# Another order of issue for adjacency, x_spans and bias around chunk 1's spread in a graph attention kernel

**Trace summary.** One profiled execution on the slowest core, in us unless ns is written; L12 is line 12 of the kernel. 1 busy time (PEld: TensorE's weight loads), 2 busy tenths in 40 slices (PEclk: granted clock), 3 DMA queues, 4 the chain that ended last, 5 costly groups with the idle time before them and its releaser, 6 DMA issues.

```text
span 109.5 us, 2576 instructions; the slowest of 8 cores (104.7 to 109.5 us)
## 1 busy us (share of the span) xinstructions
PE 100.5 (92%) x948; PEld 33.5 (31%) x948; DVE 94.0 (86%) x133; ACT 88.5 (81%) x169; POOL 61.1 (56%) x103
## 2 busy tenths in 40 slices
PE   5999979929999999999999999999999999999940
PEld 2343633302243322333333223333333233333310
DVE  3499769906288999999999999999999999999282
ACT  0786889943578999999889999999988999999820
POOL 6129669950099901998989999985099400000040
PEclk9999999975599999999999999999999999999998
DMA  2918989888014399986065000000000100000002
GB/s 49 223 50 186 229 278 299 282 216 254 15 49 101 71 323 248 395 260 254 0 152 228 0 0 0 0 6 32 16 0 9 48 0 0 3 6 0 0 0 57
DMA packets 4336, 11.87 MB, mean 108 GB/s; under 512 B 866, under 2 KB 2914, under 8 KB 4322
## 3 DMA queue, kind: packets, MB, share of 16 engines
q1 hardware_dynamic: 3858, 11.40, 34.7%
q10 hardware_dynamic: 464, 0.30, 1.5%
HBM read 10.27 MB, written 0.39 MB: 97 GB/s over the span
## 4 chain that ended last, share of the span: by engine, by line
PE 70%; DMA 16%; ACT 3%; DVE 2%; issue 2%; SPq 2%; ACTq 2%; POOL 2%
PE ring_ps L1047 35%; PE ring_ps L1104 34%; DMA adj_f<-adj_t 7%; DMA other_k<-low 5%; DMA w_sb<-w 4%; ACT probs L692 2%; SPq L428 2%; POOL mask L534 1%; ACTq L704 1%; DVE turned L856 1%; ACTq L706 1%; ACT probs L699 1%; POOL high L515 1%; DVE res L877 0%; PE ring_ps L996 0%
## 5 line engine op out<-in xcount | busy, mean ns | idle before, releaser
L692 ACT ACTIVATE probs<-ring_ps 125x500 f32<-125x500 f32 x142 | 76.0, 585 | 10.0 <-PE ring_ps L1047 6.5
L839 DVE SCALAR_TENSOR_TENSOR ring_ps<-ring_ps,mask 125x1000 f32<-125x1000 f32 x62 | 70.4, 1201 | 7.5 <-PE ring_ps L1047 6.6
L1104 PE MATMUL ring_ps<-probs,feats 125*32 125x256 f32 (+1 forms) x576 | 46.3, 394 | 0.4 <-DVE turned L856 0.2
L1047 PE MATMUL ring_ps<-self_k,other_k 64*125 64x500 f16 (+1 forms) x146 | 31.2, 426 | 0.5 <-DVE ring_ps L839 0.5
L1047 PE MATMUL ring_ps<-self_4k,other_k 64*125 64x500 f16 (+1 forms) x146 | 28.6, 384 | 2.2 <-DMA other_k<-low 1.9
L534 POOL TENSOR_SCALAR mask<-adj_f 125x500 bf16<-125x500 f32 x36 | 21.1, 607 | 7.5 <-DMA adj_f<-adj_t 6.8
L1104 PEld LDWEIGHTS ring_ps<-probs,feats 125*32 125x32 f32 x576 | 11.5, 109 | 26.6 <-issue 14.7
L1047 PEld LDWEIGHTS ring_ps<-self_k,other_k 64*125 64x125 f16 x146 | 9.7, 130 | 30.0 <-DVE ring_ps L839 22.8
L1047 PEld LDWEIGHTS ring_ps<-self_4k,other_k 64*125 64x125 f16 x146 | 10.3, 135 | 4.7 <-ACT probs L692 4.2
L845 DVE SCALAR_TENSOR_TENSOR ring_ps<-ring_ps,mask 125x500 f32<-125x500 f32 x18 | 11.4, 680 | 0.1
L600 POOL TENSOR_TENSOR res<-res,bias_sp 128x128 f32<-128x128 f32 x1 | 0.5, 453 | 19.2 <-DVE res L872 19.2
(11 more groups left out here) (103 smaller groups left out, 64.3 us busy)
## 6 DMA issues: line engine op xcount, KB each, us to landing
adj_f<-adj_t SPq DMA_DIRECT2D x8, 1000.0 KB, 8.8
adj_f<-adj_t SPq DMA_DIRECT2D x1, 750.0 KB, 7.2
x_sp<-x_spans SPq DMA_DIRECT2D x1, 384.0 KB, 12.7
x_sb<-x SPq DMA_DIRECT2D x1, 256.0 KB, 3.4
out<-res SPq DMA_DIRECT2D x2, 128.0 KB, 1.7
adj_f<-adj_t SPq DMA_DIRECT2D x1, 250.0 KB, 5.3
other_k<-high SPq DMA_DIRECT2D x4, 62.5 KB, 3.7
other_k<-low SPq DMA_DIRECT2D x4, 62.5 KB, 3.6
```

Of the source, the lines that this page charges most:

```text
L692: nc.scalar.activation(probs[:, i % RING, hh, :], bank_of(("score", i, hh))[0:P, 0:CN], ACT.Exp, scale=EXP_SCALE).then_inc(exp_made, 1)
L839: ins = nc.vector.scalar_tensor_tensor(both, both, 0.0, mask[:, i // PAIRS, :].unsqueeze(1).to_broadcast([P, 2, CN]), ALU.max, ALU.add)
L1047: ins = mm(bank_of(("score", i, 2 * half + hh))[0:P, part], other_k[rows(hh), m // JT, pr, tile(m % JT)], moving[rows(hh), c, pr, part], s ...
L1104: ins = mm(acc_of(c)[32 * h:32 * h + OC, part], feats[:, m, h, :], probs[:, (PAIRS * u + pr) % RING, hh, part], start=m == 0 and half == 0 ...
```

**Timings so far.**

| what | value |
|---|---|
| median of 3 runs (range) | 111.94 us (110.62 to 112.2) |
| profiled execution, its own time | 111.21 us |
| its span, slowest core (all cores) | 109.5 us (104.7 to 109.5) |
| busy: PE, DVE, ACT, POOL | 92%, 86%, 81%, 56% |
| chain that ended last | PE 70%, DMA 16%, ACT 3% |
| `other_k<-high`, `other_k<-low`, 62.5 KB: median to landing | 3.7 us, 3.6 us |
| `adj_f<-adj_t`, 1000 KB: median to landing | 8.8 us |
| `x_sp<-x_spans`, 384 KB: to landing | 12.7 us |

**Reference program.**

```python
h = jnp.maximum(_layernorm(x, axis=-1), 0.0)
feats = jnp.einsum('bnf,hfo->bhno', h, kernel)
f_self = jnp.einsum('bnf,hfd->hbnd', h, attention_kernel)
f_other = jnp.einsum('bnf,hfd->hbdn', h, attention_kernel_2)
scores = jnp.einsum('hbnd,hbdm->hbnm', f_self, f_other)
masked = a_h * scores
masked = jnp.where(masked >= 0, masked, 0.2 * masked)
masked = masked / jnp.sqrt(jnp.float32(ATT))
masked = masked + jnp.where(a_h == 0, jnp.float32(-1000000000.0), jnp.float32(0.0))
attn = jax.nn.softmax(masked, axis=-1)
attn = attn * jnp.where(a_h == 0, jnp.float32(0.0), jnp.float32(1.0))
node_features = jax.nn.relu(jnp.einsum('bhnm,bhmo->bhno', attn, feats) + bias)
x = x + node_features
```

**Patch.** Group 0's rest is issued ahead of the wait for the weights; group 2 goes between chunk 1's two spreads, and bias and x_spans behind chunk 2's. The spread of `other_k` goes by pairs of heads (four transfers of 64 rows by 1,000 B, as before four), with a semaphore for each pair, and TensorE waits for one pair at a time. GpSimd parts the weights behind mask 0, makes mask 3 and chunk 2's rstd before it parts chunk 1's projection; ScalarE makes `ident_16` and `take_off` behind its read of the first `hT`.

```diff
@@ -215,7 +215,8 @@
         low_made = [sem("low_made_%d" % k) for k in range(1, CHUNKS)]
         proj_copied = sem("proj_copied")
         high_late = [sem("high_late_%d" % k) for k in range(1, CHUNKS)]
-        spread_in = [[sem("spread_in_%d_%d" % (k, side)) for side in (SELF, OTHER)] for k in range(1, CHUNKS)]
+        spread_other = [[sem("spread_other_%d_%d" % (k, pr)) for pr in range(PAIRS)] for k in range(1, CHUNKS)]
+        spread_self = [sem("spread_self_%d" % k) for k in range(1, CHUNKS)]
         times_4_late = sem("times_4_late")
         feats_made = sem("feats_made")
         clip_made = sem("clip_made")
@@ -408,13 +409,14 @@
             sp.dma_start(x_flat[:, per:], x[:, per:]).then_inc(x_loaded[1], 16)
             sp.dma_start(adj_f[:, 0, 0:CN], adj_t[0][:, 0:CN]).then_inc(adj_first, 16)
             sp.wait_ge(x_loaded[1], 16)
+            sp.dma_start(adj_f[:, 0, CN:], adj_t[0][:, CN:]).then_inc(adj_loaded[0], 16)
             sp.wait_ge(w_stacked, 32)
-            sp.dma_start(adj_f[:, 0, CN:], adj_t[0][:, CN:]).then_inc(adj_loaded[0], 16)
-            for g in range(1, ADJ_RING):
-                sp.dma_start(adj_f[:, g, :], adj_t[g]).then_inc(adj_loaded[g], 16)
-            sp.dma_start(bias_bc[:, :], bias.to_broadcast([P, H * D])).then_inc(bias_loaded, 16)
-            sp.dma_start(bias_sp[:, :], bias_spans).then_inc(spans_loaded, 16)
-            sp.dma_start(x_sp[:, :, :, :].rearrange("p c b d -> p (c b d)"), x_spans).then_inc(spans_loaded, 16)
+            sp.dma_start(adj_f[:, 1, :], adj_t[1]).then_inc(adj_loaded[1], 16)
+
+            def late_loads():
+                sp.dma_start(bias_bc[:, :], bias.to_broadcast([P, H * D])).then_inc(bias_loaded, 16)
+                sp.dma_start(bias_sp[:, :], bias_spans).then_inc(spans_loaded, 16)
+                sp.dma_start(x_sp[:, :, :, :].rearrange("p c b d -> p (c b d)"), x_spans).then_inc(spans_loaded, 16)
 
             def spread(k, side):
 
@@ -423,15 +425,23 @@
                 for part, made_by, at_least, src in ((0, high_late[n], 1, high[:, BLOCKS + n, :]),
                                                      (1, low_made[n], 1, low[:, n, :])):
                     sp.wait_ge(made_by, at_least)
-                    for copy in range(2):
-                        first = 2 * copy + part if side == OTHER else 2 * part + copy
-                        sp.dma_start(dst[first::PARTS, k, :, :], src[rows(side), :])\
-                          .then_inc(spread_in[n][side], 16)
+                    for r in range(PAIRS):
+                        if side == OTHER:
+                            at = src[64 * side + r:64 * side + 64:PAIRS, :].unsqueeze(1).to_broadcast([OC, 2, CN])
+                            sp.dma_start(dst[part::2, k, r, :], at).then_inc(spread_other[n][r], 16)
+                        else:
+                            sp.dma_start(dst[2 * part + r::PARTS, k, :, :], src[rows(side), :])\
+                              .then_inc(spread_self[n], 16)
 
             for g in range(ADJ_RING, GROUPS):
-                if g < ADJ_RING + CHUNKS - 1:
-                    spread(g - ADJ_RING + 1, OTHER)
-                    spread(g - ADJ_RING + 1, SELF)
+                if g == ADJ_RING:
+                    spread(1, OTHER)
+                    sp.dma_start(adj_f[:, 2, :], adj_t[2]).then_inc(adj_loaded[2], 16)
+                    spread(1, SELF)
+                elif g == ADJ_RING + 1:
+                    spread(2, OTHER)
+                    spread(2, SELF)
+                    late_loads()
                 sp.wait_ge(mask_made, JT * (g - ADJ_RING + 1))
                 sp.dma_start(adj_f[:, g % ADJ_RING, :], adj_t[g]).then_inc(adj_loaded[g], 16)
             sp.wait_ge(bias_loaded, 16)
@@ -520,7 +530,7 @@
                                         ALU.subtract).then_inc(low_made[k - 1], 1)
 
             def late_times_4(k):
-                pool.wait_ge(spread_in[k - 1][SELF], 16 * 4)
+                pool.wait_ge(spread_self[k - 1], 16 * 4)
                 nc.gpsimd.tensor_scalar(self_4k[:, k, :, :], self_k[:, k, :, :], 4.0, 1.0, ALU.mult, ALU.mult)\
                   .then_inc(times_4_late, 1)
 
@@ -604,16 +614,16 @@
                 pool.wait_ge(rectified, CHUNKS)
                 nc.gpsimd.tensor_tensor(r, r, x_sp[:, c, t, :], ALU.add).then_inc(finished, 1)
 
-            part_weights()
             rstd_of(1)
             make_mask(0)
+            part_weights()
             scale_late(1)
             part_late(1)
             make_mask(1)
             make_mask(2)
+            make_mask(3)
+            rstd_of(2)
             part_proj(1)
-            rstd_of(2)
-            make_mask(3)
             scale_late(2)
             part_late(2)
             done = 0
@@ -706,18 +716,17 @@
                 act.dma_start(w_sb[rows(copy), PLAIN:], w[:, PLAIN:]).then_inc(w_stacked, 16)
             act.wait_ge(eps_made, 1)
             nc.scalar.activation(primed[:, :], eps[0:1, :], ACT.Sqrt).then_inc(table_primed, 1)
-            act.wait_ge(const_made, 3)
-            nc.scalar.activation(ident_16[:, :], ident[:, :], ACT.Copy).then_inc(ident_16_made, 1)
-            act.wait_ge(const_v, 3)
-            nc.scalar.activation(take_off[OTHER][:, :], ident[:, :], ACT.Copy, scale=minus_low[:, OTHER:OTHER + 1])\
-              .then_inc(take_off_made, 1)
             act.wait_ge(moments_made, JT)
             nc.scalar.activation(std[:, :], moments[:, 0:JT, 1], ACT.Sqrt, bias=eps[:, :]).then_inc(std_made, 1)
             act.wait_ge(table_primed, 1)
             nc.scalar.activation(primed[:, :], eps[0:1, :], ACT.Exp).then_inc(table_primed, 1)
-            nc.scalar.activation(take_off[SELF][:, :], ident[:, :], ACT.Copy, scale=minus_low[:, SELF:SELF + 1])\
-              .then_inc(take_off_made, 1)
             read_hT(0)
+            act.wait_ge(const_made, 3)
+            act.wait_ge(const_v, 3)
+            for side in (OTHER, SELF):
+                nc.scalar.activation(take_off[side][:, :], ident[:, :], ACT.Copy, scale=minus_low[:, side:side + 1])\
+                  .then_inc(take_off_made, 1)
+            nc.scalar.activation(ident_16[:, :], ident[:, :], ACT.Copy).then_inc(ident_16_made, 1)
             for n in range(len(EARLY)):
                 act.wait_ge(early_made, n + 1)
                 read_high(n, bank_of(("early", n)))
@@ -1071,10 +1080,10 @@
                     pe.wait_ge(times_4, 1)
                 elif i == 1:
                     pe.wait_ge(stacked_a, 2)
-                elif pr == 0 and c == 0 and m % JT == 0:
-                    pe.wait_ge(spread_in[m // JT - 1][OTHER], 16 * 4)
+                elif c == 0 and m and m % JT == 0:
+                    pe.wait_ge(spread_other[m // JT - 1][pr], 16 * 2)
                 elif pr == 0 and c and m == 0:
-                    pe.wait_ge(spread_in[c - 1][SELF], 16 * 4)
+                    pe.wait_ge(spread_self[c - 1], 16 * 4)
                     pe.wait_ge(times_4_late, c)
                 scores(i, self_4k, True).then_inc(first_s, 1)
```

**Outcome.** The edit saved 3.8% of the run time.

| | before | after |
|---|---|---|
| median (range) | 112.07 us (110.62 to 112.22), 4 runs | 107.49 us (107.37 to 107.58), 4 runs |
| ratio, 95% interval | | 0.962 (0.953 to 0.972) |
| span of the slowest core, profiled execution | 109.5 us | 105.7 us |
| spans of all cores | 104.7 to 109.5 us | 104.4 to 105.7 us |

The change is 3.8% faster, within the range given and 1.0 us above the time named. Ratios and intervals leave out executions that ran longer with one die, or single cores, at a lower clock: of the kernel before four of seven in the experiments' first call (111.63 to 112.41 us, which leaves 109.14 to 110.05) and three of thirteen in the second, 109.74 and 117.68 us in experiment 1, 110.28 us in experiment 2, and five of twelve in experiment 6.

A forecast was written before the change was run, and what follows sets the result against it. TensorE bounds the steady part, a transfer the place where the change acts. Slowest core: 109.5 - 4.8 - 0.9 - 0.4 = 103.4 us of span; with 1.7 and about 1 added, given as 106.4, named 106.5, range 105.0 to 109.3.

The forecast's parts named there:

- The wait for chunk 1's spread and the half clock behind it: First scores of key chunk 1: TensorE's 1.95 us wait and the low clock after it go, together 4.8 us.
- How long a piece takes: Last piece of chunk 1's other_k spread: 3.6 us to landing instead of 5.46, cutting the wait by up to 1.9 us.
- Which part clears the queue: Before chunk 1's spread: issuing group 2, bias and x_spans behind it leaves the queues nearly empty when it goes out.
- Mask 1: GpSimd makes mask 1 sooner, so VectorE's 0.88 us wait for it goes; counted as 0.9 us.
- The prologue: ScalarE's 0.39 us take_off and a 0.29 us copy no longer precede std; most of 0.5 us goes, counted as 0.4.
- The way to the other side: Step 16: chunk 2's spread lands late behind groups 2 and 3, wait and half clock return, leaving about 112 us.
- The split by pairs: First scores of chunk 1: pair 0 may start before pair 1 is there; no size of its own given.

The follow-up runs named there:

- experiment 1: The kernel before with only adjacency group 2 moved behind chunk 1's spread of other_k, bias and x_spans behind chunk 2's; 107.42 and 107.55 us in two of four executions.
- experiment 2: The changed kernel with adjacency group 2, bias and x_spans issued ahead of chunk 1's spread again; median of four 107.01 us, ratio 0.976.
- experiment 6: The changed kernel with every load of adjacency, x_spans and bias issued where the kernel before issued it; 111.47 us, ratio 0.996.

**Why the prediction was right, and where its steps missed.**

**The wait for chunk 1's spread and the half clock behind it: right, 4.6 us of 4.8.** The forecast was that TensorE's 1.95 us wait for the last piece of `other_k` and the half clock after it would go, worth 4.8 us on the slowest core. Between steps 5 and 8 the slowest core won 2.0 us, and the low clock at steps 8 to 16 had cost it 2.6 (13.24 us before, 10.67 on a core without it). This is the main cause of the 4.6 us by which the median fell (112.07 to 107.49): with no load moved but all the rest of the change in place, the kernel took 111.47 us, 0.996 of before, and the wait stood there again, up to 2.7 us. On one core of the changed kernel chunk 1's spread was still late (5.57 us to landing for its last piece, TensorE waiting 0.43 us at step 9).

**How long a piece takes: misread.** The prediction put 3.6 us to landing in place of 5.46, from the page's median of 3.6 to 3.7. None of the pieces of `other_k` took that on the slowest core: chunk 1's took 5.0 to 5.5 us and chunk 2's 2.1 to 2.3, and the median lies between the two. After the change chunk 1's last piece took 4.27 us on the slowest core. It also had the last piece behind 2 MB of adjacency under way; when it was issued, at 18.42, group 1 had landed (18.26) and group 2 and x_spans had not (21.23 and 22.95).

**Which part clears the queue: half told.** The prediction gave the wait's end to moving group 2, bias and x_spans behind the spread, and to the earlier issue of group 0 only an earlier mask. The runs show two edits that each do it alone. Moving only those loads behind the spread gave 107.4 and 107.6 us in two of four executions. Moving only group 0 ahead of the wait for the weights took 108.23 us, 0.970 of before, with steps 5 to 8 at 4.0 us on all eight cores; in the kernel before, the queues had stood at a share of 0.05 to 0.14 from 6 to 8 us on seven cores (0.30 on the eighth). With that one line moved the last load ahead of the spread, x_spans, landed at 18.4 to 21.2 us in place of 20.1 to 23.0. With the loads put back ahead of the spread, but group 0 early and the rest of the change in place, the kernel took 107.01 us (median of four), the same as the whole change on that chip (106.99). The wait thus had two cures, and the page of the kernel before showed the gap (its third slice, 5.5 to 8.2 us: DMA 1 of 10, 50 GB/s between slices of 223 and 186) as plainly as the wait. Neither cure alone may be as sure as both: among four executions of each kernel with the loads moved alone, or put back with group 0 early, one was slow on a single core (109.74 and 110.28 us; no trace of them was taken), and none of the eight of the whole change was. The Trainium skill, page "DMA: Bandwidth & Descriptors", section "Queues, rings and completion order", says that the descriptors one issuing engine has put in its ring are taken up in that order on each DMA engine. The traces agree for the most part: the last 62.5 KB landed in 5.46 us behind loads still under way, and low parts in 2.8 to 4.3 us where only those loads had been moved behind them. The place in the order is not all of it: the piece that took 5.57 us on one core of the changed kernel was issued 2.2 us ahead of group 2, with the queues at 0.00 to 0.13 from 14 to 18 us. What held it is not shown.

**Mask 1: the term of 0.9 us was wrong, it is 0.** The prediction took VectorE's 0.88 us wait for mask 1 off the slowest core's span. That wait did go. Yet steps 0 to 5 took 6.3 us with it and 6.3 without it. Beside VectorE stood ScalarE, which copies the projection and feats there and then runs ten exponentials of 0.57 us back to back. In the kernel before TensorE waited 0.33 us for it on seven cores, and on the slowest 0.49 us for VectorE instead; now it waits 0.33 us for ScalarE there too. A wait counts only if nothing else on the way was as late, and the cores without that wait showed before the change that 6.3 to 6.4 us is what this stretch takes. The 0.9 us was also counted twice: the 4.8 us were the whole difference between the slowest core and one that had no wait for mask 1 either. The cover ends where the mask is later still: with no load moved, one core's VectorE waited 2.5 us for a mask there, and its steps 0 to 5 took 8.7 us.

**The prologue: 0.4 us, right on the slowest core, absent on others.** The prediction had most of 0.5 us go with two copies of ScalarE that no longer stand ahead of std. With them gone, `normed_twice` starts at 5.20 to 5.26 us instead of 5.70 to 5.75 on all cores, but on cores 0 and 1 step 0 starts at 11.9, no earlier than before (11.6 and 11.5). Core 1 after, timeline:

```profile
4.21 2.77 PE L1123 MATMUL ring_ps<-warm 128*128 128x512 bf16 x6
...
5.21 0.69 DVE L807 TENSOR_TENSOR normed_twice<-centred,rstd 125x512 f32<-125x512 f32 x1
...
6.77 0.80 PE L991 MATMUL ring_ps<-ident,normed_twice 125*128 125x125 f32 x4
```

Its input was there at 5.90; TensorE was still at the fixed number of warming matmuls until 6.8. On core 6 the same transposes started at 6.09. In the change's two profiled executions the cores without any wait span 104.4 to 104.7 us where step 0 starts by 11.4, and 105.1 to 105.2 where it starts at 11.9.

**The way to the other side came, at a quarter of its price.** The prediction named as the strongest risk that chunk 2's spread would now go out behind groups 2 and 3, with the wait and the half clock back at step 16. It did land late (6.04 us on core 6), and TensorE waited 0.9 and 1.0 us there on two cores, which made steps 8 to 16 of the slowest 1.2 us longer; their clock stayed at 1.00 through it. With that spread of `other_k` issued ahead of group 3, its pieces landed in 2.0 to 3.2 us, steps 8 to 16 took 10.7 us on all cores, and the time was 106.91 us against 106.99: that group 3 delays the spread is shown by the traces, a gain from removing the wait is not.

So the sum should have been 109.5 - 4.6 - 0 - 0.4 + 1.2 = 105.7 us of span, against 103.4 forecast and 105.7 measured. The time named, 106.5, was nearer than its own span partly because 1 us had been added for the slowest of eight cores, though the sum was already one for the slowest core, and partly by a slip: 103.4 + 1.7 + 1 is 106.1, not 106.4. That it came within 1.0 us of the measured 107.49 is in part luck.

**The split by pairs and GpSimd's order.** The prediction said that pair 0 may start before pair 1 is there. It did on three cores of the changed kernel: on the slowest, step 8 started at 21.57, with pair 0's last piece landed at 20.91 and pair 1's at 22.02. On the two others step 8 started at 21.57 and 22.11, and pair 1's last piece landed at 22.08 and 23.76. As an estimate from these times, a wait for all four pieces would have held step 8 on the three by about 0.5, 0.5 and 1.7 us. No run left out the split alone, so its worth in the time is not shown; by itself, with no load moved, it brought nothing measurable. GpSimd's order seems to be worth something beside the early group 0: with group 0 early and the old order, steps 0 to 5 took 6.7 to 7.5 us, since the weights came 1.1 us later on the core looked at and GpSimd did them first; with the new order 6.3. It was not tested by itself.

**What to carry to other kernels.**

- Before moving big prefetches behind a small transfer that the critical path wants, look for an idle gap in the queue ahead of them: a semaphore wait of the issuing engine that holds back a load which doesn't need it can cost nearly as much as the wrong order, and one moved line alone gave a ratio of 0.970 (0.963 to 0.977).
- Look at the transfers on the critical path one by one before taking their median: here 3.6 us was the median of pieces of 5.0 to 5.5 us and pieces of 2.1 to 2.3.
- Price a wait by the time between two marks on the bounding engine (step starts here), compared between cores with and without the wait, not by the idle time in front of one instruction: 0.88 us of idle was worth 0.
- Ask what the earlier start of a load shares its way with: the weights (+1.1 us) and the next spread (up to 6.04 us to landing) were each made late by a load that had been helped.

**What the runs showed of the hardware.**

The low clock does not follow the length of the wait alone. In the kernel before, core 7 waited 1.95 us for the spread and got 0.50 for some 6 us afterwards. In the same execution core 4 waited 1.43 us and got 0.53 from 24 to 26 us, while core 5 waited 1.56 us and kept 1.00. With no load moved, core 1 waited 2.0 us at the same place and kept 1.00. Windows, that kernel, core 1:

```profile
22.00:24.00 2.00, 0.26 (x4) 0.09 (x2) 0.17 (x1) 1.36 (x3) 1.39 (x3) 1.00 0.52 142
24.00:26.00 2.00, 1.70 (x18) 0.67 (x22) 1.24 (x2) 0.31 (x1) 0.00 (x0) 1.00 0.31 66
```

Its steps 8 to 16 took 10.7 us, core 7's before 13.2. A wait of 1.4 to 2.7 us at this place thus cost either its own length or its own length and 1.4 to 2.6 us more, and what decides between them these runs do not show.
